# Zero fill of the rows that Q is scattered to: issued in the three count products instead of the first gather pass

### What is the reference?

```python
x = layernorm(x + segment_sum(xw[etype, src], dst))          # L0: x times a weight per edge type
x = layernorm(x + (x + segment_sum(x[src] + x[dst], dst) / max(count, 1)))   # L1: mean of neighbours
x = layernorm(x + two GCN layers (h[src] * dinv[src] * dinv[dst], summed over dst, relu))  # L2
h = silu([x[row], x[col], attr, w / 5] @ ew1 + eb1)          # L3: edge MLP, row = src, col = dst
m = silu(h @ ew2 + eb2)
agg = segment_sum(m, row)
x = layernorm(x + (x + silu([x, agg] @ nw1 + nb1) @ nw2 + nb2))
```

### What was edited?

The 28 DMAs that fill `q_starts` leave the chunks of the first gather pass. A new ScalarE part of each product's block issues 9, 9 and 10 of them, one behind the other, from the start of the block, and waits there until they have landed. The fill of `slots` stays.

```diff
--- before.py
+++ after.py
@@ -631,7 +631,6 @@
                     def _(act):
 
                         wide = zeros[:, :].rearrange("p (o n) -> p o n", o=1)
-                        per = EP // P // NCH * H // 512
                         for u in range(2):
                             act.sem_inc(counts_out[u], 16)
                         for _ in range(4):
@@ -642,9 +641,6 @@
                                 slot_lanes.rearrange("p t w -> p (t w)")[:, ds(c * (TA * W // NCH), TA * W // NCH)]
                                 .rearrange("p (a b) -> p a b", b=512),
                                 wide.to_broadcast([P, TA * W // NCH // 512, 512])).then_inc(zeroed, 16)
-                            act.dma_start(
-                                q_starts[ds(c * (CH * P), CH * P), :].rearrange("(p a b) h -> p a (b h)", p=P, b=4),
-                                wide.to_broadcast([P, per, 512])).then_inc(zeroed, 16)
                             if not first:
                                 act.wait_ge(scanned[u], i * 1)
                             nc.scalar.copy(PS[4 + u][:, 0:CH], same[:, ds(c * CH, CH)]).then_inc(masks_made, 1)
@@ -656,7 +652,7 @@
                                 act_counts(act, i, u, c)
                         act.wait_ge(win_made, 1)
                         by_pairs(act, NCH, chunk)
-                        act.wait_ge(zeroed, 16 * 2 * NCH)
+                        act.wait_ge(zeroed, 16 * NCH)
                         for u in range(2):
                             act.wait_ge(counts_out[u], 16 * (BT // 2 + 1))
 
@@ -1044,6 +1040,16 @@
                         sp.dma_start(bufs[s], counts[ds(t, 1), :, :].rearrange("o p n -> (o p) n")).then_inc(tile_in[s], 16)
                     unless(sp, lambda: in_fours(sp, tile))
 
+                @block.scalar
+                def _(act):
+                    wide = zeros[:, :].rearrange("p (o n) -> p o n", o=1)
+                    per = EP // P // NCH * H // 512
+                    for c in range(NCH * turn // 3, NCH * (turn + 1) // 3):
+                        act.dma_start(
+                            q_starts[c * (CH * P):(c + 1) * (CH * P), :].rearrange("(p a b) h -> p a (b h)", p=P, b=4),
+                            wide.to_broadcast([P, per, 512])).then_inc(zeroed, 16)
+                    act.wait_ge(zeroed, 16 * (NCH + NCH * (turn + 1) // 3))
+
                 @block.tensor
                 def _(pe):
                     def tile(i, s, t, first):
```

### Where does the old version spend its time?

One profiled execution on the slowest core, in us unless ns is written; L12 is line 12 of the kernel. 1 busy time (PEld: TensorE's weight loads), 2 busy tenths in 40 slices (PEclk: granted clock), 3 DMA queues, 4 the chain that ended last, 5 costly groups with the idle time before them and its releaser, 6 DMA issues. The chain is left out here.

```text
span 6477.8 us, 136818 instructions
## 1 busy us (share of the span) xinstructions
PE 4094.8 (63%) x33555; PEld 3064.8 (47%) x33556; DVE 4056.2 (63%) x13596; ACT 2308.6 (36%) x4845; POOL 3345.8 (52%) x3285
## 2 busy tenths in 40 slices
PE   6624333333333333848686219888888888888997
PEld 2411111111111113848685117777777777777886
DVE  1657777777777775989796335555555555555444
ACT  2143444444333330000001115455555455455554
POOL 0577777777777762000000577666666666667100
PEclk6556667666666665979797559999999999999998
DMA  6187666666666652848482345555555555555322
GB/s 227 68 304 249 222 218 222 224 218 218 228 231 232 232 185 104 331 155 316 172 314 79 123 148 191 171 185 183 182 186 185 171 179 184 182 182 173 98 87 70
DMA packets 547623, 1234.76 MB, mean 191 GB/s; under 512 B 203028, under 2 KB 243853, under 8 KB 510078
## 3 DMA queue, kind: packets, MB, share of 16 engines
q1 hardware_dynamic: 258268, 621.42, 28.4%
q10 hardware_dynamic: 160290, 406.74, 16.7%
q0 software_dynamic: 128608, 202.58, 9.6%
HBM read 617.24 MB, written 626.78 MB: 192 GB/s over the span
## 5 line engine op out<-in xcount | busy, mean ns | idle before, releaser
L1524 POOL DMA_INDIRECT slots<-wide_buf,key_flat x1568 | 1594.8, 1017 | 761.3 <-issue 543.5
L583 POOL DMA_INDIRECT wide_buf<-rel_table,get_rows x1568 | 1628.6, 1039 | 551.2 <-issue 530.0
L836 PE MATMUL PS<-xt 128*128 128x392 bf16 x2496 | 735.5, 417 | 1231.1 <-DVE xt L812 1203.5
L836 PEld LDWEIGHTS PS<-xt 128*128 128x128 bf16 x2496 | 204.3, 110 | 1666.7 <-DVE xt L812 1543.3
L1560 DVE SCALAR_TENSOR_TENSOR wide_buf<-wide_buf,same 128x128 f32<-128x128 f32 x1567 | 551.2, 352 | 594.6 <-issue 589.5
L812 DVE TENSOR_SCALAR xt<-lane,key_rel 128x392 bf16<-128x392 f16 x2496 | 830.8, 333 | 0.0
L1055 PE MATMUL PS<-xt,wide_buf 128*128 128x192 bf16 x7203 | 634.4, 252 | 263.5 <-DVE xt L1090 159.6
L1708 PE MATMUL PS<-xt 128*128 128x128 f32 x4024 | 606.5, 297 | 231.8 <-DVE cross L1594 228.4
L1055 PEld LDWEIGHTS PS<-xt,wide_buf 128*128 128x128 bf16 x7203 | 621.1, 143 | 277.8 <-DVE xt L1090 161.1
L1594 DVE TENSOR_TENSOR cross<-cross,PS 128x128 f32 x2012 | 568.5, 283 | 199.2 <-PE PS L1708 137.0
L607 DVE TENSOR_TENSOR_SCAN wide_buf<-PS,wide_buf 128x56 f32<-128x56 f32 x1792 | 402.7, 309 | 435.9 <-DMA wide_buf<-rel_table,get_rows 435.9
(11 more groups left out here) (268 smaller groups left out, 5446.4 us busy)
## 6 DMA issues: line engine op xcount, KB each, us to landing
wide_buf<-counts SPq DMA_DIRECT2D x147, 1568.0 KB, 8.5
slots<-zeros ACTq DMA_DIRECT2D x28, 6656.0 KB
xt<-slots SPq DMA_DIRECT2D x503, 364.0 KB
q_starts<-zeros ACTq DMA_DIRECT2D x28, 3584.0 KB
wide_buf<-q_starts SPq DMA_DIRECT2D x56, 1792.0 KB
counts<-node ACTq DMA_DIRECT2D x52, 1568.0 KB, 5.8
sums<-wide_buf SPq DMA_DIRECT2D x28, 1792.0 KB, 10.1
rel_table<-wide_buf ACTq DMA_DIRECT2D x49, 512.0 KB, 2.6
```

The lines of the kernel that those rows point to most:

```text
L583: nc.gpsimd.indirect_dma_start(G[u][:, k, :], None, table, rows(get_rows[:, u, k:k + 1]))\
L836: ins = nc.tensor.matmul(PS[b][:, 0:WC], place_hot[b][:, j, :], key_hot[b][:, j, :], start=j == 0, stop=j == WJ - 1)
L1524: nc.gpsimd.indirect_dma_start(slots, rows(put_at[:, u, k:k + 1]), RB[u][:, k, :], None)\
```

### What were the times without the change?

| | |
|---|---|
| time, median of 3 | 6484.02 us (6472.23 to 6490.56) |
| profiled execution | 6479.54 us, span 6477.8 us |
| PE / DVE / ACT / POOL busy | 63% / 63% / 36% / 52% of the span |
| DMA | 1234.76 MB, mean 191 GB/s |
| HBM read / written | 617.24 MB / 626.78 MB |
| first gather pass, gathers issued | 221 to 2406 us |
| product of L1 | about 2541 to 2822 us |
| products of L2 | about 2851 to 3138 us and 3182 to 3475 us |

### What happened to the run time?

Run time stayed within half a per cent, up by 0.16%.

| | before | after |
|---|---|---|
| median | 6481.96 us (6468.71 to 6495.42, 20 runs) | 6492.71 us (6478.37 to 6503.77, 20 runs) |
| span of the profiled execution | 6477.8 us | 6484.4 us |
| ratio | | 1.0016, 95% interval 1.0009 to 1.0022 |

What follows compares the result with a forecast made beforehand. GpSimd's gather issue was taken to bound the first gather pass and VectorE the products; 90 us lost in the products less 5 us saved in the pass gave 6569 us, range 6505 to 6640 us.

Steps and rivals of the forecast that it cites:

- Step 1: First gather pass: GpSimd's issue rate bounds; 5.17 us gap per loop turn stays; 0 to 60 us saved, most likely 5.
- Step 2: Products: at 382 GB/s 112 MB need 292 us, a block lasts about 285; about 10 us more each, 30 in all.
- Step 3: Products: evenly split bandwidth puts VectorE 9 tiles behind, 45 us each, 135 in all; 90 us taken between 30 and 135.

### Why was the prediction wrong, and where it held?

The forecast was 6569 us; 6492.71 us was measured, 0.16% above the 6481.96 us of before. The direction held, the size missed by a factor of eight, and that the direction held is luck, since the loss came from another stage and by another mechanism than the ones forecast.

**The main cause of the measured outcome** is an alignment in the gather pass. GpSimd issues 1568 gathers one after the other and sets the length of that pass. A gather takes it about 0.94 us, or about 1.27 us (a slow gather) for about half of those issued while VectorE makes count masks. With the fill of `q_starts` gone, the burst of zeros at a chunk's start ends sooner. At its loop's turn VectorE then waits 0.3 to 0.6 us and no longer 3.9 us, starts counting 3.5 us earlier in every second chunk, and meets 14 to 18 slow gathers there in place of 14: 14 where the wait was 0.31 us or less, 18 where it was 0.57 us or more. The gathers' busy time grew from 1628.6 to 1639.6 us, and the pass ended 10.9 us later. With a useless reduction of 3.42 us put on VectorE per two chunks, so that counting started late again, each of these chunks had 13 slow gathers, the gathers' busy time was 1625.8 us, and the kernel took 6481.01 us, as before the change. With the fill merely moved to the middle of each chunk, so that VectorE started early but all traffic stayed in the pass, the kernel took 6502.34 us; but more of its added slow gathers lie in the other chunks, where VectorE didn't start earlier.

The Trainium skill, page "SBUF — State Buffer", section Who interferes with whom, says that a VectorE instruction in a two-port mode and GpSimd lock each other out, GpSimd's writing of DMA descriptors included, while a tensor_reduce never does. The traces agree in part. In the turns of the loop slow gathers lie only in the stretches of mask making with TENSOR_SCALAR, and the added TENSOR_REDUCE made none slow; that the masks run in a two-port mode no run here shows. In the first chunk, ahead of the loop, all 56 gathers are slow, at 1.07 to 1.41 us, and VectorE ran TENSOR_TENSOR there and no TENSOR_SCALAR; first a gather of that chunk, then VectorE beside it:

```profile
253.88 1.40 POOL L583 DMA_INDIRECT wide_buf<-rel_table,get_rows  x1 [0.30 <-issue]
```

```profile
249.35 7.32 DVE L716 TENSOR_TENSOR xt<-node,count_bf 128x512 bf16<-128x512 bf16 x13
```

So slow gathers go with more kinds of VectorE work than the masks. Why the early place is so sensitive is open; one chunk differs from the next by whole gathers, which looks like two repeating patterns falling in or out of step.

**Step 1: the fill costs the gather pass only a gap of 5 us per turn of the loop, the gap stays, and about 5 us are saved.** The gap stayed, twelve times 5.1 to 5.2 us. That GpSimd sets the pass held too. What failed is the sign: I looked for what the fill holds up on the engine that bounds, and not for what it holds up on VectorE, whose timing changes how long that engine's instructions take. The row was there to be read: between 500 and 2300 us VectorE waited 47.5 us in all for "issue" ahead of its counts.

**Step 2: at 382 GB/s the 112 MB of a product need 292 us where the block lasts 285, so about 10 us more per product at least.** (The difference is 7 us, rounded up.) The 382 GB/s were read from a stretch in which little but zeros was moved. Loads and fill together moved 427 GB/s in the product, so 112 MB need 112 / 0.427 = 262 us and fit. By the two traces the three products grew by 4.4 us together; with the fill added to the products and left in the gather pass as well they did not grow, and the kernel took 6479.02 us, a ratio of 0.9996 (0.9987 to 1.0006).

**Step 3: with an even split of the bandwidth between loads and fill VectorE falls 45 us behind per product; 90 us in all between this and step 2.** This is the term that carried the error. The split isn't even: the loads kept about 315 GB/s, the fill took the rest, and the 90 us came out as 0 to 4 us. A load of the first product landed after 11.0 us where it had taken 8.1, which the four buffers cover at 5.2 us a tile. From the first to the last of its 49 reductions in that product VectorE took 250.8 us with no fill, with one and with two. The evidence for an even split was the slow landing of a store during a burst of zeros; that was a store into HBM beside writes into HBM, and not a load out of it. The Trainium skill, page "DMA: Bandwidth & Descriptors", section Queues, rings and completion order, says that each DMA engine goes round the queues and drains a whole packet from one before it turns to the next. By the records of the trace a piece of the loads has 11 KB (78.68 MB in 7056) and one of the fill 2 KB (33.03 MB in 16272). If the page's packets differ in size in the same way, taking turns favours the loads; no run here shows that, or changed the size of the pieces alone.

**What held:** VectorE sets the pace of the products, and the room there is nearly used up. With the fill doubled the kernel took 6688.25 us in one run: the extra 103 MB found no room, and VectorE stood 71.5 us at the end of the first product.

### What carries over to other kernels?

A DMA rate read from a stretch of writes alone is no ceiling for loads and writes together: when work is moved beside other traffic, price it by the room left at the mixed rate, and by the deadline that the buffers give a load, not by an even share. And when something leaves a stretch, list every wait that ends with it, those of engines off the critical path too. An engine that is released earlier can slow the one that bounds: here a delay of 3.5 us on VectorE in every second chunk was worth about 12 us of 6480. A gain of that size hangs on tenths of a us in the alignment, so it has to be measured again after every change nearby.

### What did the runs show of the hardware?

- Loads from HBM and a fill of HBM together moved 423 to 427 GB/s on one core; the fill and the gathers together moved 381 to 382 GB/s, and a fill with no loads and no gathers beside it 385.
- The loads kept their pace against one fill queue, however much was queued in it: the first product's 49 tiles took 250.8 us from first to last reduction with 9 or 18 fills issued in it.
- A loop turn cost VectorE 3.9 us of waiting under a burst of zeros and 0.3 to 0.6 us without it; GpSimd's gap at its turn was 5.1 to 5.2 us in nearly all turns, whether the burst was long or short.
- A gather of GpSimd took 0.94 us with VectorE idle and mostly 0.98 or 1.27 us beside its TENSOR_SCALAR masks. With the masks 3.5 us earlier the slow ones in a chunk went from 14 to between 14 and 18, by a wait that differed by 0.3 us; with the masks put back late it was 13.
- Beside TENSOR_TENSOR of bf16 in the first chunk, with two inputs from SBUF, all 56 gathers took 1.07 to 1.41 us; beside the 3.42 us TENSOR_REDUCE none took over 0.95 us.
